# Value-output products spread over four steps, expert weights split a stage earlier, and the last two row sets transposed by TensorE, in a one-layer decoder kernel

## Chip, cores and metric

The kernel runs on one core of one Trainium2 chip. The metric is the device time of one execution in microseconds, the median of the runs. The engines are named as the profile names them: PE is TensorE, ACT ScalarE, DVE VectorE, POOL GpSimd, SP SyncE, whose queue starts the DMAs.

## What is computed

One decoder layer on x of 4 x 1024 x 512 (4096 rows of 512), float32, in three parts, each on a normalised x and added to x:

```python
x = x + mixer(layernorm(x))          # in_proj, grouped causal conv, gate, MLP, out_w
x = x + cross_attention(layernorm(x), ctx, mask)   # 8 heads, 64 keys a batch
x = x + ffn(layernorm(x))
# ffn: n = 4096 rows, E = 8 experts that share We and be, cap = n // E
probs = softmax(h @ Wg);  best = argmax(probs);  mask = one_hot(best)
gate = sum(probs * mask)
locations = cumsum(mask, axis=0) - 1          # runs over all 4096 rows, in order
mask = mask * (locations < cap)
out = gate * mask * (h @ We + be)
```

The running count `locations` makes the rows of the third part an ordered chain: each set of 128 rows needs the counts of all sets before it.

## The kernel before

All products are made of float16 pairs: a factor is split into a high part and a remainder, and `product3` (lines 65 to 73) issues three matmuls for each 128 x 128 piece. So each operand costs one ScalarE pass (the high part) and one VectorE pass (the remainder).

**First stage** (`a_pe`, `a_act`, `a_dve`, `a_pool`, `a_sp`). Eight tiles of 512 rows go through the mixer. Behind the last tile, `a_pe` makes the attention's weights out of the small matrices: K and V of the context (8 products of 12 matmuls), 4 bias products, 16 products M (Wq with K) and 16 value-output products (V with Wo, `VW_JOB`), 4 a batch, 3 matmuls each. Each product has one of eight PSUM banks in turn; ACT writes the high part (semaphore `p_hi`), DVE the remainder (`p_evac`). While the last tile's output is summed into x (`x1_part`, DVE, four of them), ACT has nothing to do.

**Last stage** (`b_pe` and so on). It goes through 32 sets of 128 rows, a software pipeline written out by hand: in iteration n each engine does, in a fixed order, its share of several sets. The set numbers are s = n-4 (scores), v = n-5 (transposes of the probabilities), p = n-6 (value product, x2, statistics), w = n-8 (router and experts), y = n-9 (running count, output). Per iteration and engine, in program order:

- PE: the first 3 matmuls of S(s), two small ones for the count of y (the *location* products, L1294 and L1295), the other 9 of S(s), four transposes of the probabilities of v (L1265, called T here: T0 to T31), the 12 matmuls of the value product of p (PV), the router product R of w (12 small matmuls) and the expert product WE of w (12).
- ACT: `gbe`(y), `prT` high (v), eight exponentials (s), `e` (w), `xn` and `x3hl` (p).
- DVE: the chain of y (`kv`, `gf`, `gk`, sum), `sc` and `mx` (s), `prT` remainder (v), the sum x2 (p), the router's chain up to the one-hot row `oh` (w), `ri` and `rw` (s), the statistics of p.
- POOL: `bias`, `seen` (y), the remainder of the rows `x3hl` (n-7), the `bo` addition (s), the `be` addition (y), `rs` and `nb` (p), the product `ex` (s).
- SP: loads, the two DMA transposes `x3T` of each row set (L1254), the stores.

So the chain of a set is: S, `sc`, `mx`, exponentials, `ri`, `rw`, `ex`, T, `prT`, PV, x2, statistics, `rs`, `nb`, `xn`, `x3hl`, DMA transpose, R and WE, `oh`, location product, output.

Two things are extra. The expert weights We and Wg are split into their pairs in iteration n = 6 (`split_weights`, s == 2) on ACT and DVE. And the rows of the eighth tile are normalised only here (`ROWS7`): statistics at s = 8 to 11, `normalise_x` on ACT at s = 12 to 15, `xt_lo_part` on POOL (L203) and `transpose_x` on SP (L183) at s = 13 to 16, these two ahead of the other work of their iteration.

## Time and profile before

| | us |
|---|---|
| median of 3 runs | 1304.22 (1304.0 to 1304.48) |
| the profiled execution | 1305.51 |
| its span | 1303.7 |
| PE busy | 1253.9 (96%) |
| DVE busy | 782.2 (60%) |
| ACT busy | 594.9 (46%) |
| POOL busy | 540.7 (41%) |

The span is cut into three parts by what PE does: weights and first tile from the start, the tiles of the first stage up to about 955 us, the small products up to 990 and the last stage from there. A timeline row gives the start, the duration, engine, line and operation, and in brackets the idle time of that engine before it and what ended it. "x16" with one duration is a merged row of 16 instructions. Matmuls are pipelined: one of 512 columns is listed with 0.38 us, but the next starts 0.216 us later. The granted clock is given as a share of 2.4 GHz, so 0.5 is 1.2 GHz.

### The profile page before, as it was taken

How to read it: one execution, taken by the hardware profiler on the slowest of the kernel's cores; microseconds unless marked ns; L12 is line 12 of the kernel's file. 1: busy time of each engine (PE TensorE's matmuls, PEld its weight loads, DVE VectorE, ACT ScalarE, POOL GpSimd, SP SyncE). 2: the span in 40 equal slices, each digit the busy share in tenths (PEclk: the TensorE clock that was granted, in tenths of full speed). 3: DMA queues.
4: the chain of work that ended last, by engine and by line, in shares of the span. 5: the costliest groups of instructions: out<-in, count | busy, mean ns of one | idle time of the engine just before them, and what ended most of it. 6: DMA issues, size and time to landing. Idle time of an engine off the chain costs nothing. (4 is left out here: it accounts for less than half of the span.)

```text
span 1303.7 us, 20146 instructions
## 1 busy us (share of the span) xinstructions
PE 1253.9 (96%) x6844; PEld 638.2 (49%) x6844; DVE 782.2 (60%) x1857; ACT 594.9 (46%) x1440; POOL 540.7 (41%) x515
## 2 busy tenths in 40 slices
PE   5999999999999999999999999999998799999996
PEld 1455455445545544554554455455453354445553
DVE  6766357536645743654684365466756577777774
ACT  5643244315325431532543253255266576766662
POOL 1424324504422440442343044234203587887774
PEclk9999999999999999999999999999999899999998
DMA  9700112113011211301121130124012343553332
GB/s 329 256 1 2 33 49 82 33 41 90 5 29 49 82 33 42 90 9 25 49 82 33 41 90 17 48 55 141 1 66 74 97 120 116 134 142 98 90 82 65
DMA packets 130181, 95.08 MB, mean 73 GB/s; under 512 B 108064, under 2 KB 108832, under 8 KB 126112
## 3 DMA queue, kind: packets, MB, share of 16 engines
q1 hardware_dynamic: 129216, 93.71, 25.3%
q8 instruction: 56, 0.92, 0.3%
q14 instruction: 45, 0.37, 0.1%
q10 hardware_dynamic: 864, 0.08, 0.0%
HBM read 44.48 MB, written 24.12 MB: 53 GB/s over the span
## 5 line engine op out<-in xcount | busy, mean ns | idle before, releaser
L70 PE MATMUL bank<-xT,in_w 128*128 128x512 f16 x512 | 194.2, 379 | 4.3 <-DVE work L933 2.7
L72 PE MATMUL bank<-xT,in_w 128*128 128x512 f16 x512 | 194.0, 379 | 0.0
L71 PE MATMUL bank<-xT,in_w 128*128 128x512 f16 x512 | 194.0, 379 | 0.0
L203 POOL TENSOR_TENSOR xn<-xn 128x512 f16<-128x512 f32 x64 | 74.0, 1161 | 164.2 <-ACT xn L199 164.2
L1109 POOL TENSOR_TENSOR hsum<-hsum,hh 128x512 f32<-128x512 f32 x48 | 61.1, 1274 | 164.5 <-DVE hh L968 164.5
L837 ACT ACTIVATE work<-bank 128x512 f16<-128x512 f32 x64 | 37.3, 583 | 160.1 <-PE bank L72 160.1
L859 ACT ACTIVATE hT<-hh 128x512 f16<-128x512 f32 x64 | 40.3, 630 | 142.6 <-DVE hh L968 142.6
L972 DVE SCALAR_TENSOR_TENSOR hT<-hh,hT 128x512 f16<-128x512 f32 x64 | 73.8, 1153 | 44.5 <-ACT hT L859 44.5
L70 PE MATMUL bank<-hT,conv_fc_w 128*128 128x512 f16 x256 | 97.0, 379 | 0.0
L71 PE MATMUL bank<-hT,conv_fc_w 128*128 128x512 f16 x256 | 97.0, 379 | 0.0
L72 PE MATMUL bank<-hT,conv_fc_w 128*128 128x512 f16 x256 | 97.0, 379 | 0.0
L70 PE MATMUL bank<-out_w,hT 128*128 128x512 f16 x256 | 97.0, 379 | 0.0
L71 PE MATMUL bank<-out_w,hT 128*128 128x512 f16 x256 | 97.0, 379 | 0.0
L72 PE MATMUL bank<-out_w,hT 128*128 128x512 f16 x256 | 97.0, 379 | 0.0
L196 ACT ACTIVATE xn<-xs,nb,rs 128x512 f32<-128x512 f32 x60 | 48.3, 805 | 105.2 <-DMA xT<-xn 78.1
L1348 ACT ACTIVATE ex<-sc,mx 128x64 f32<-128x64 f32 x256 | 85.3, 335 | 17.2 <-DVE mx L1470 17.2
L224 POOL TENSOR_TENSOR rs<-va,mhalf 128x4 f32<-128x4 f32 x16 | 16.3, 1020 | 169.4 <-DVE va L217 169.4
L1015 DVE SCALAR_TENSOR_TENSOR xs<-bank,xs 128x512 f32<-128x512 f32 x32 | 22.1, 692 | 104.3 <-PE bank L72 104.3
L1114 POOL TENSOR_TENSOR qsum<-qsum,sq 128x512 f32<-128x512 f32 x48 | 82.6, 1721 | 0.0
L70 PEld LDWEIGHTS bank<-xT,in_w 128*128 128x128 f16 x512 | 50.0, 98 | 64.1 <-DVE work L933 6.1
L72 PEld LDWEIGHTS bank<-xT,in_w 128*128 128x128 f16 x512 | 50.0, 98 | 60.5
L71 PEld LDWEIGHTS bank<-xT,in_w 128*128 128x128 f16 x512 | 50.0, 98 | 54.8
(259 smaller groups left out, 3176.4 us busy)
## 6 DMA issues: line engine op xcount, KB each, us to landing
xs<-in_x_dram SPq DMA_DIRECT2D x8, 1024.0 KB, 5.6
x_scratch<-xs SPq DMA_DIRECT2D x8, 1024.0 KB, 3.9
out_dram<-xs SPq DMA_DIRECT2D x32, 256.0 KB, 2.3
x2t_scratch<-mT SPq DMA_DIRECT2D x7, 1024.0 KB, 3.9
xs<-x_scratch SPq DMA_DIRECT2D x24, 256.0 KB, 3.1
xT<-x2t_scratch SPq DMA_DIRECT2D x4, 1024.0 KB, 5.1
x2T_odd<-x2t_scratch SPq DMA_DIRECT2D x3, 1024.0 KB, 6.6
stage<-in_fc_wT_dram SPq DMA_DIRECT2D x2, 1024.0 KB, 9.4
```

The lines of the kernel that those rows point to most:

```text
L70: pe.matmul(out, l_hi, r_hi, start=start and n == 0, stop=False)
L71: pe.matmul(out, l_hi, r_lo, start=False, stop=False)
L72: mm = pe.matmul(out, l_lo, r_hi, start=False, stop=stop and n == last)
L196: act.activation(xf[:, s % 2, :], rows[:, s, :], ACT.Identity, bias=nb[:, s:s + 1], scale=rs[:, s:s + 1]).then_inc(xn_done, 1)
L203: pool.tensor_tensor(xhl[:, s % 2, 1, :], xf[:, s % 2, :], xhl[:, s % 2, 0, :], ALU.subtract)\
L837: act.activation(cv[:, g % 2, 0:2, HALO:HALO + HALF], bank[0][:, :].rearrange("p (i q) -> p q i", q=2), ACT.Copy, scale=P_SCALE / (W_SCALE ...
L859: act.activation(hT[:, 0, q, :], hh[:, q % 2, :], ACT.Copy, scale=H_SCALE / (P_SCALE * W_SCALE)).then_inc(h_hi, 1)
L972: dve.scalar_tensor_tensor(hT[:, 1, g, :], hh[:, g % 2, :], H_SCALE / (P_SCALE * W_SCALE), hT[:, 0, g, :], ALU.mult, ALU.subtract).then_in ...
L1015: dve.scalar_tensor_tensor(xs[:, half, s, :], bank[OUT_BANK[s]][:, :], 1.0 / (H_SCALE * W_SCALE), xs[:, half, s, :], ALU.mult, ALU.add).th ...
L1109: pool.tensor_tensor(hsum[:, :], first_h, hh[:, g % 2, :], ALU.add)\
L1114: pool.tensor_tensor(qsum[:, :], first_q, sq[:, g % 2, :], ALU.add)\
L1348: e = act.activation(ex[:, s % 4, h, :], sc[:, s % 2, h, :], ACT.Exp, scale=-1.0, bias=mx[:, s % 2, h:h + 1], accum_out=su[:, s % 2, h:h + 1])
```

## The change

Seven edits, all at the two ends of the last stage:

1. The 16 value-output products leave the first stage. PE makes those of batch s behind S(s) in iterations s = 0 to 3 (`value_out`), in banks 0, 4, 5 and 7. ACT evicts two ahead of the exponentials of s and two behind them; DVE writes all four remainders behind `mx`(s), ahead of `prT`, x2 and `ri`.
2. S(0) waits for the M products only. R(0) and SP's load of `be` wait for all products, and with it all that SP issues in its loop.
3. The expert weights are split in the first stage: ACT after its attention weights, DVE behind the third and fourth `x1_part`, and the mask is computed behind the first. `wg_raw`, `x2T_odd` and the first rows are loaded earlier.
4. The buffers of the last stage are laid out in another order, so that those written early lie where the first stage is done.
5. POOL's `xt_lo_part` and SP's `transpose_x` for the eighth tile's rows move behind the `bo` addition and behind the `x3T` transposes of their iteration.
6. Where there is no S any more (v = 31), T31 goes behind the value product of set 30. For p = 30 and 31 the statistics come directly behind x2.
7. The normalised rows of the last two sets (30 and 31) are not transposed by DMA: PE transposes them in float32 into bank 4 (`rows3_T`), ACT and DVE write the pair from there (`rows3_hi`, `rows3_lo`); `x3hl` and POOL's remainder for them are gone.

```diff
sp.dma_start(we_raw[:, :, :], We.rearrange(kn, p=P)).then_inc(w_landed["we"], 16)
+            sp.dma_start(wg_raw[:, :, :], Wg.rearrange(kn, p=P)).then_inc(w_landed["wg"], 16)
...
-            pe.wait_ge(p_wlo, PIECES + 5)
-            pe.wait_ge(kv_lo, 2 * KD)
-            for b in range(B):
-                for c in range(PAIRS):
-                    product3(pe, slot(VW_JOB + PAIRS * b + c)[:, :],
-                             [(vbd[:, 0, c, b, :], vbd[:, 1, c, b, :], wo16[:, 0, c, :], wo16[:, 1, c, :])])\
-                        .then_inc(p_job, 1)
...
+            act.wait_ge(w_landed["we"], 16)
+            act.activation(we_w[:, 0, :, :], we_raw[:, :, :], ACT.Copy, scale=W_SCALE).then_inc(c_hi, 1)
+            act.wait_ge(w_landed["wg"], 16)
+            act.activation(wg_w[:, 0, :, :], wg_raw[:, :, :], ACT.Copy, scale=W_SCALE).then_inc(c_hi, 1)
...
-            for n in range(B * PAIRS):
-                act.wait_ge(p_job, VW_JOB + n + 1)
-                act.activation(vw_w[:, n // PAIRS, 0, n % PAIRS, :], att_bank(VW_JOB + n)[:, :],
-                               ACT.Copy, scale=1.0 / V_SCALE).then_inc(p_hi, 1)
...
+                    if last and s == 0:
+                        dve.tensor_scalar(maskb[:, :, :], masku[:, :, :], BIG, -BIG, ALU.mult, ALU.add).then_inc(c_mask, 1)
+                    if last and s >= 2:
+                        k = slice(2 * (s - 2), 2 * (s - 1))
+                        dve.wait_ge(c_hi, 1)
+                        dve.scalar_tensor_tensor(we_w[:, 1, k, :], we_raw[:, k, :], W_SCALE, we_w[:, 0, k, :],
+                                                 ALU.mult, ALU.subtract).then_inc(c_lo, 1)
...
+            dve.wait_ge(c_hi, 2)
+            dve.scalar_tensor_tensor(wg_w[:, 1, :, :], wg_raw[:, :, :], W_SCALE, wg_w[:, 0, :, :],
+                                     ALU.mult, ALU.subtract).then_inc(c_lo, 1)
...
+        S_B, PT_B, PV_B, T3_B = bank[1:5]
+        VW_BANK = (bank[0], bank[4], bank[5], bank[7])
...
+            sp.wait_ge(p_evac, ALL_JOBS)
+            sp.dma_start(be_row[:, :], be.partition_broadcast(P)).then_inc(w_landed["be"], 16)
...
-                if real(v):
+                if 0 <= v < BY_DMA:
...
+                q = s - ROWS7_AT - SUBS - 1
+                if 0 <= q < SUBS:
+                    transpose_x(sp, ROWS7, q, x2T_last)
...
+            def value_out(b):
+                for c in range(PAIRS):
+                    pe.wait_ge(p_evac, VW_JOB + (PAIRS * (b - 1) + c + 1 if b > 0 else 0))
+                    product3(pe, VW_BANK[c][:, :],
+                             [(vbd[:, 0, c, b, :], vbd[:, 1, c, b, :], wo16[:, 0, c, :], wo16[:, 1, c, :])])\
+                        .then_inc(p_job, 1)
+
+            def probs_T(v):
+                pe.wait_ge(pr_done, v + 1)
+                at_least(pe, pt_lo, v)
+                transpose4(PT_B, ex[:, v % 4, :, :].rearrange("p h n -> p (h n)"), pt_tr)
+
+            def rows3_T(w):
+                pe.wait_ge(xn3_done, w + 1)
+                at_least(pe, t3_lo, w - BY_DMA)
+                transpose4(T3_B, xn3[:, w % 2, :], t3_tr)
...
-                        pe.wait_ge(p_evac, VW_JOB + 9)
+                        pe.wait_ge(p_evac, VW_JOB)
+                        pe.wait_ge(p_wlo, PIECES + 5)
+                        pe.wait_ge(kv_lo, 2 * KD)
...
+                if 0 <= s < B:
+                    value_out(s)
+                if real(v) and real(s):
+                    probs_T(v)
                 if real(p):
+                    if p == 0:
+                        pe.wait_ge(p_evac, VW_JOB + PAIRS)
                     pe.wait_ge(pt_lo, p + 1)
                     at_least(pe, x2_done, p)
                     product3(pe, PV_B[:, :], pairs(prT[:, p % 2], vw_w[:, p // BSUBS], range(PAIRS)))\
                         .then_inc(pv_done, 1)
...
+                if real(v) and not real(s):
+                    probs_T(v)
+                if w == BY_DMA - 1:
+                    rows3_T(BY_DMA)
                 if real(w):
                     x3 = x3T[:, w % 2]
                     if w == 0:
-                        pe.wait_ge(c_lo, 2)
-                    pe.wait_ge(x3_landed[w % 2], 32 * (w // 2 + 1))
+                        pe.wait_ge(c_lo, 3)
+                        pe.wait_ge(p_evac, ALL_JOBS)
+                    if w < BY_DMA:
+                        pe.wait_ge(x3_landed[w % 2], 32 * (w // 2 + 1))
+                    else:
+                        pe.wait_ge(t3_lo, w - BY_DMA + 1)
...
+                    if w == BY_DMA:
+                        rows3_T(BY_DMA + 1)
...
+            def value_out_hi(n):
+                act.wait_ge(p_job, VW_JOB + n + 1)
+                act.activation(vw_w[:, n // PAIRS, 0, n % PAIRS, :], VW_BANK[n % PAIRS][:, :],
+                               ACT.Copy, scale=1.0 / V_SCALE).then_inc(p_hi, 1)
+
+            def rows3_hi(w):
+                act.wait_ge(t3_tr, w - BY_DMA + 1)
+                act.wait_ge(we_done, w - 1)
+                act.activation(x3T[:, w % 2, 0], T3_B[:, :].rearrange("p (k n) -> p k n", k=KD), ACT.Copy)\
+                   .then_inc(t3_hi, 1)
...
+                if 0 <= s < B:
+                    for c in range(2):
+                        value_out_hi(PAIRS * s + c)
...
+                if 0 <= s < B:
+                    for c in range(2, PAIRS):
+                        value_out_hi(PAIRS * s + c)
+                if w == BY_DMA - 1:
+                    rows3_hi(BY_DMA)
...
+                if w == BY_DMA:
+                    rows3_hi(BY_DMA + 1)
...
-                q = s - ROWS7_AT - SUBS - 1
-                if 0 <= q < SUBS:
-                    xt_lo_part(pool, ROWS7, q)
+                if t == 0:
+                    pool.wait_ge(p_evac, M_JOB)
+                    pool.wait_ge(kv_lo, 2 * KD)
...
+                q = s - ROWS7_AT - SUBS - 1
+                if 0 <= q < SUBS:
+                    xt_lo_part(pool, ROWS7, q)
...
+            def rows3_lo(w):
+                dve.wait_ge(t3_hi, w - BY_DMA + 1)
+                dve.tensor_tensor(x3T[:, w % 2, 1], T3_B[:, :].rearrange("p (k n) -> p k n", k=KD), x3T[:, w % 2, 0],
+                                  ALU.subtract).then_inc(t3_lo, 1)
...
+                if 0 <= s < B:
+                    for c in range(PAIRS):
+                        value_out_lo(PAIRS * s + c)
...
+                if real(p) and p >= BY_DMA:
+                    rows3_stats(p)
+                if w == BY_DMA - 1:
+                    rows3_lo(BY_DMA)
```

ACT at the start of the last stage; `conv_fc_w<-bank` is the eviction of a value-output product, `in_w<-bank` that of an M product, `ex` the exponentials. Before:

```order
L913 ACTIVATE in_w<-bank6 128x4x128 [waits p_job]
L917 ACTIVATE conv_fc_w<-bank1 128x512 [waits p_job]
L917 ACTIVATE conv_fc_w<-bank7 128x512 [waits p_job]
L917 ACTIVATE conv_fc_w<-bank2 128x512 [waits p_job]
L917 ACTIVATE conv_fc_w<-bank3 128x512 [waits p_job]
L917 ACTIVATE conv_fc_w<-bank0 128x512 [waits p_job]
```

Now, the whole of set 0 and the head of set 1:

```order
L910 ACTIVATE in_w<-bank6 128x4x128 [waits p_job]
L1353 ACTIVATE conv_fc_w<-bank0 128x512 [waits p_job]
L1353 ACTIVATE conv_fc_w<-bank4 128x512 [waits p_job]
L1383 ACT_TABLE_LOAD
L1383 ACTIVATE ex,su<-sc,mx 128x64 [waits mx_done]
L1383 ACTIVATE ex,su<-sc,mx 128x64 x7
L1353 ACTIVATE conv_fc_w<-bank5 128x512 [waits p_job]
L1353 ACTIVATE conv_fc_w<-bank7 128x512 [waits p_job]
L1373 ACTIVATE prT<-bank2 128x512 [waits pt_tr]
L1353 ACTIVATE conv_fc_w<-bank0 128x512 [waits p_job]
L1353 ACTIVATE conv_fc_w<-bank4 128x512 [waits p_job]
```

The sixteen evictions in a row are now four an iteration, around the exponentials; the table load stands behind the first two of them, where it stood behind all sixteen.

POOL in the last iteration with a remainder of the eighth tile (L203). Before:

```order
L1421 TENSOR_TENSOR ex<-ex,rw 128x512 [waits rw_done]
L203 TENSOR_TENSOR xn<-xn 128x512 [waits xh_done]
L1386 TENSOR_TENSOR bias<-stage,maskb 128x512 [waits sc_done]
L1393 TENSOR_TENSOR seen<-seen,oh 128x8 [waits seen_done,loc_done]
L1396 TENSOR_TENSOR x3hl<-xn3,x3hl 128x512 [waits x3_hi]
L1404 TENSOR_TENSOR xs<-xs,bo_row 128x512 [waits x1_landed0]
L1409 TENSOR_TENSOR xs<-xs,gbe 128x512 [waits y_done,gbe_done]
```

Now:

```order
L1466 TENSOR_TENSOR ex<-ex,rw 128x512 [waits rw_done]
L1428 TENSOR_TENSOR bias<-stage,maskb 128x512 [waits sc_done]
L1435 TENSOR_TENSOR seen<-seen,oh 128x8 [waits seen_done,loc_done]
L1438 TENSOR_TENSOR x3hl<-xn3,x3hl 128x512 [waits x3_hi]
L1446 TENSOR_TENSOR xs<-xs,bo_row 128x512 [waits x1_landed0]
L203 TENSOR_TENSOR xn<-xn 128x512 [waits xh_done]
L1454 TENSOR_TENSOR xs<-xs,gbe 128x512 [waits y_done,gbe_done]
```

The remainder went from the second to the sixth place of the iteration.

DVE in the iterations n = 37 and 38, at the end of the kernel, with the change; `xs<-bank3` is x2 of set 31, bank 6 holds the router's product, bank 4 the transposed rows:

```order
L1540 SCALAR_TENSOR_TENSOR xs<-bank3,xs 128x512 [waits bo_done,pv_done]
L1486 BN_STATS bn3<-xs 128x6 [waits x2_done]
L56 MEMSET pad_dve 128x1 [waits bn3_done]
L1489 BN_AGGR mv3<-bn3 128x2
L1492 TENSOR_SCALAR nm3<-mv3 128x1 [waits nb3_done,mv3_done]
L1493 TENSOR_SCALAR va3<-mv3 128x1
L1498 TENSOR_TENSOR x3T<-bank4,x3T 128x512 [waits t3_hi]
L1547 TENSOR_REDUCE lm<-bank6 128x1 [waits r_done]
L1550 TENSOR_SCALAR nl<-lm 128x1 [waits den_done,lm_done]
L1551 SCALAR_TENSOR_TENSOR eqp<-bank6,lm,prio 128x8
L1554 TENSOR_REDUCE pm<-eqp 128x1 [waits eqp_done]
L1559 TENSOR_SCALAR oh<-eqp,pm 128x8 [waits kept_done,seen_done,loc_done,pm_done]
```

Before, the router's chain stood between x2 and the statistics, and there was no L1498.

## Rows read from the trace of the kernel before

**Rows 1.** TensorE's waits over the whole span: releaser, us in total, times, longest
```profile
PE bank L1265 <- POOL ex L1421: 14.2, 10, 2.6
...
PE bank L70 <- DMA x3T<-x3hl: 4.5, 2, 2.9
```

**Rows 2.** TensorE's timeline, transposes of T0 to T4, T30, T31: start us, us, instruction
```profile
999.39 0.80 PE L1265 MATMUL bank<-ident,ex 128*128 128x128 f32 x4 [2.46 <-POOL ex L1421]
...
1005.15 0.66 PE L1265 MATMUL bank<-ident,ex 128*128 128x128 f32 x4 [0.85 <-POOL ex L1421]
...
1012.62 0.66 PE L1265 MATMUL bank<-ident,ex 128*128 128x128 f32 x4 [1.63 <-POOL ex L1421]
...
1026.02 0.66 PE L1265 MATMUL bank<-ident,ex 128*128 128x128 f32 x4 [2.63 <-POOL ex L1421]
...
1036.32 0.60 PE L1265 MATMUL bank<-ident,ex 128*128 128x128 f32 x4
...
1264.50 0.60 PE L1265 MATMUL bank<-ident,ex 128*128 128x128 f32 x4
...
1272.66 1.04 PE L1265 MATMUL bank<-ident,ex 128*128 128x128 f32 x4 [2.04 <-POOL ex L1421]
```

**Rows 3.** ScalarE's timeline: end of the first stage, start of the last
```profile
957.12 0.47 ACT L898 ACTIVATE sq<-bank,bkv 128x256 f32<-128x256 f32 x1 [13.78 <-PE bank L72]
...
979.80 10.31 ACT L917 ACTIVATE conv_fc_w<-bank 128x512 f16<-128x512 f32 x16
...
990.13 1.28 ACT L1348 ACT_TABLE_LOAD   x1
...
1005.84 0.60 ACT L1341 ACTIVATE prT<-bank 128x512 f16<-128x512 f32 x1 [2.37 <-PE bank L1265]
...
1006.34 0.34 ACT L1348 ACTIVATE ex<-sc,mx 128x64 f32<-128x64 f32 x1
```

**Rows 4.** VectorE's timeline, the same two places
```profile
955.73 0.69 DVE L1015 SCALAR_TENSOR_TENSOR xs<-bank,xs 128x512 f32<-128x512 f32 x1 [1.90 <-PE bank L72]
...
980.43 10.40 DVE L1088 SCALAR_TENSOR_TENSOR conv_fc_w<-bank,conv_fc_w 128x512 f16<-128x512 f32 x16
...
1009.12 0.20 DVE L1498 RECIPROCAL ri<-su 128x8 f32<-128x8 f32 x1
...
1014.91 3.37 DVE L1435 SCALAR_TENSOR_TENSOR we_w<-we_raw,we_w 128x2048 f16<-128x2048 f32 x1 [4.26 <-ACT we_w L1326]
```

**Rows 5.** Timeline of all engines, one of the four slow steps
```profile
1114.07 0.81 ACT L1363 ACTIVATE xn<-xs,nb,rs 128x512 f32<-128x512 f32 x1 [3.01 <-POOL nb L1417]
...
1116.99 1.17 POOL L203 TENSOR_TENSOR xn<-xn 128x512 f16<-128x512 f32 x1 [1.96 <-ACT xn L199]
...
1119.50 1.16 POOL L1396 TENSOR_TENSOR x3hl<-xn,x3hl 128x512 f16<-128x512 f32 x1
...
1119.95 0.73 DVE L1494 TENSOR_SCALAR oh<-eqp,pm 128x8 bf16<-128x8 f32 x1
...
1120.56 0.26 ACT L1356 ACTIVATE e<-bank,nl 128x8 f32<-128x8 f32 x1
...
1120.93 0.98 DVE L1502 TENSOR_SCALAR rw<-ri,attends 128x8 f32<-128x8 f32 x1
...
1123.07 0.55 POOL L1415 TENSOR_TENSOR rs<-va,mhalf 128x1 f32<-128x1 f32 x1
...
1123.92 0.81 ACT L1363 ACTIVATE xn<-xs,nb,rs 128x512 f32<-128x512 f32 x1 [3.01 <-POOL nb L1417]
```

**Rows 6.** Timeline of all engines, the end of the last stage
```profile
1293.64 0.19 PE L70 MATMUL bank<-wg_w,x3T 128*128 128x8 f16 x1 [2.87 <-DMA x3T<-x3hl]
...
1297.91 0.17 PE L1295 MATMUL bank<-seen,ones_b 128*128 128x8 bf16 x1
```

**Rows 7.** Busy us of PE, PEld, DVE, ACT, POOL; then PEclk, DMA share, GB/s
```profile
1024.00:1034.40 10.40, 8.38 (x46) 3.93 (x47) 4.87 (x19) 5.04 (x21) 5.65 (x7) 0.84 0.15 35
...
1272.60:1277.40 4.80, 4.74 (x16) 2.33 (x17) 0.69 (x1) 1.73 (x3) 2.54 (x4) 0.64 0.25 49
```

116 lines of the change are left out of this document (46 added, 70 removed).

## The prediction

> **What bounds the kernel now.** I read four views, in this order. First TensorE's waits over the whole span [rows 1]: it waits 14.2 us for the GpSimd product that ends the probabilities (`ex`) and 4.5 us for DMA transposes (`x3T`), little against 1303.7 us, and most of it lies in the last stage. Second, when TensorE starts the four transposes of each set of 128 tokens in that stage, T0 to T31 [rows 2]. From T4 on the steps are 8.56 us apart and TensorE has no idle time before them, so TensorE bounds the middle and nothing off it counts there. Three places stand out. The start: T0 at 999.39, T1 5.76 later, T2 7.47, T3 13.4, T4 10.3 us. The four steps behind T12: 9.85 us each (ScalarE's `xn` to the next, 1114.07 to 1123.92 [rows 5]). The end: T31 is 8.16 us behind T30 after 2.04 us of idle, and the span goes on for 31 us behind it. Third, ScalarE's and VectorE's timelines at the start [rows 3, 4]: the last thing before the stage is 16 value-output products, which both engines split in 10.4 us (0.65 each) with nothing else going on. Fourth, all engines in one of the slow steps and in the end [rows 5, 6], and the granted clock [rows 7].
>
> The sum is made against the span of 1303.7 us. The profiled run took 1305.51 and the median of the runs is 1304.22, so I take the sum off the median.
>
> **First stage.** The expert weights' split (ScalarE 1.9, VectorE 3.37 us [rows 4]) moves to where both engines wait for TensorE: ScalarE is idle 13.78 us before the first K eviction at 957.12 [rows 3], VectorE 1.90 before each of the four x1 sums [rows 4]. `We` is issued at 945.4 and takes 5.1 us, so ScalarE is done by about 952.6. VectorE's two halves of 1.7 fit behind the third x1 sum (953.83 to 955.5, next due 955.73) and the fourth (956.4 to 958.1, then 0.18 for `wg`; its next work, the first K remainder, needs ScalarE's eviction of 957.12 and two writes behind it). The mask (1.2 us) fits behind the first. Cost nought; without that cover it would be up to 3.4 us.
>
> **Start of the last stage.** The first score product S0 now waits for the split of the 16 M products alone, 980.45, where the value-output group starts now [rows 4]. Durations, all [rows 3, 4]: a product of 3 matmuls 0.65 us; a ScalarE eviction 0.50 from start to start; a VectorE one 0.62 to 0.65; eight exponentials 2.78 until `ri` starts (1006.34 to 1009.12); `ri` and `rw` 0.24 each; GpSimd's `ex` 1.04.
> S0 runs 980.5 to 983.1, `sc` and `mx` end at 984.7. ScalarE evicts two value-output products until 985.2, and only then loads the exponential's table, since it stands before the first exponential: 1.28 us [rows 3], which lay in an idle time before and is now on the path. Exponentials 986.4, two more evictions behind them until 990.2. VectorE has its four remainders ahead of `ri`, so `ri` starts at 990.95 and not at 989.2. With `rw` and `ex`, **T0 starts at 992.65** (before 999.39).
> From there a step is ScalarE's and VectorE's, not TensorE's. T to `prT` 0.69, `prT` 0.50, two evictions 1.0, exponentials 2.7, two evictions 1.1, the last remainder 0.65, `prT`'s remainder 0.6, `ri`, `rw` and `ex` 1.7: **T1 at 1001.7**. From T2 on the residual sum (0.65) and the statistics with `rs` and `nb` (1.0 and 0.85, about 1.9, as from `rw`'s end to `rs` and from `rs` to `xn` [rows 5]) come in too, 11.4 us a step: **T2 at 1013.1, T3 at 1024.6**. Before, the same chains without the four products were 5.76 and 7.47, and T3's 13.4 held the weights' split. So the lead of 6.7 us at T0 is 3.5 at T1, -0.5 at T2 and 1.4 at T3: the 10.4 us taken away come back as about 3.9 us in each of three steps, plus table and queue order, and the split's removal gives 5 to 6.
> Behind T3 TensorE takes over. Before, T3 to T4 took 10.3 and not 8.56 us: the clock granted in 1024.0 to 1034.4 is 0.84, that is part of it at 1.2 GHz in place of 2.4, behind 2.63 us of idle [rows 2, 7]. In my walk TensorE idles at least 3.6 us before T3, so I leave that loss of 1.7 us in. `x3T` of the first tokens waits on SyncE for all 16 products (1019.9) and is wanted at 1027.7: issued 1020.5, 2.5 us of issue and about 1.3 more, behind `be`'s load, still in time. **Gain at the start 1.4 us**; bounds -1 (each T a little slower at 1.2 GHz, `x3T` a little late) and 3.1 (the clock holds behind T3).
>
> The Trainium skill (ScalarE: Activation LUTs, What ACT_TABLE_LOAD costs) gives 2.66 us for a switch, a drain included, against 1.28 for the row here. By the page the gain at the start would be 0. By the row it is 1.4, and in the trace ScalarE stands idle behind the load, so a drain cannot be seen in it.
>
> **Steps T12 to T16.** The eighth tile's normalisation adds two ScalarE operations and one GpSimd remainder (1.17 us). GpSimd has the remainder at the head of its step and idles 1.96 us until ScalarE has done it [rows 5]; the rest of GpSimd's queue, 7.9 us, runs without a gap into `rs`. With the remainder behind the `bo` addition its input is 1.8 us old and the idle goes. What is late next is the loop `nb` - ScalarE (`xn` to the end of the exponentials, 1114.07 to 1120.56, 6.5) - `ri`, `rw` and statistics (2.5 until `rs` at 1123.07, less the 0.75 that `rw` is held, 1.75) - `rs`, `nb` 0.85: 9.1 us. One thing lengthens it. VectorE's small `oh` and `rw` take 0.73 and 0.98 us here, where a GpSimd instruction is running (`oh` ends at 1120.68, GpSimd's `x3hl` at 1120.66), against 0.23 in the steady steps with GpSimd idle [rows 5]. In the new order `oh` comes 6.7 us behind `rs`, and the `yb` addition runs there from 6.6 to 7.9: `ri` slips to 7.9, and the period is 9.53. Against 9.85 that is 0.32 in each of four steps: **gain 1.3 us**; bounds 0.4, and 2.8 (9.15 us, if `oh` gets in ahead).
>
> **The end.** With the value products of set 30 (PV30) ahead of T31, TensorE does not idle 2.04 us and then run at 1.2 GHz (0.64 granted in 1272.6 to 1277.4 [rows 7]): PV30 270.5 to 273.1 (times from here less 1000), T31 there, the router and expert products of row set 28 until 276.4. Then VectorE is late: `prT`'s remainder 274.4, x2 of set 30 at 275.0, its statistics, now ahead of the router's maximum, until 276.8, `oh` of 28 at 277.5 to 277.7. TensorE's location product 28 at 277.8, PV31 until 280.4, the row transposes of set 30, router and experts of 29 until 283.8. x2 of 31 at 280.6, statistics, the split of the transposed rows 282.4 to 283.05, `oh` of 29 at 283.95; location 29; the router of 30 waits for `kept` of 29 (284.4); the row transposes of set 31 (their `xn3` ends 284.55); experts of 30 until 287.85; location 30; router of 31 at 288.35; experts of 31 until 291.3; location 31 at **291.3, before 1297.91** [rows 6]. The chain behind it, 5.8 us to the end of the span, is the same. **Gain 6.6 us**: of it 2.9 is the wait for the last DMA transpose [rows 6]; the rest, 3.7, is T31's new place and the two slow-clock stretches that go, about 1.5 each less what VectorE takes back. The added work is 8 transposes and two splits of about 0.65 on each engine, in the gaps VectorE leaves. Bounds: 4.5 (both ends of VectorE's chain stretched by GpSimd, or one slow-clock stretch of 1.5) and 7.
>
> The skill's page on TensorE (TensorE: Matmul & The Clock Gate, Part 4: PE-mode transpose) says a transpose doesn't count as activity for the clock. By it the clock could fall at the row transposes and cost the 1.5 us above. In the trace four transposes a step stand in 230 us of 8.56 us steps (T4 to T30), which neither shows nor excludes it.
>
> **Sum.** 1.4 + 1.3 + 6.6 = 9.3 us: 1304.2 - 9.3 = **1295.0 us**. Bounds of the terms together: -1 + 0.4 + 4.5 = 3.9 and 3.1 + 2.8 + 7 = 12.9, that is 1300.3 and 1291.3.
>
> **Rivals.**
> (a) The start is better than I walk it: the clock holds behind T3 and `oh` gets in ahead: 3.1 + 2.8 + 6.6 = 12.5 us, 1291.7. For it: T4 to T30 never fall. Against it: the gaps before T3 (2.63 us) and T31 (2.04) were both followed by a slow stretch [rows 2, 7].
> (b) The wait is only exchanged at the end: rows come through VectorE's queue instead of the DMA, where x2, statistics, split and router chain stand one behind another. If `xn3` of 30 and 31 come no earlier than the DMA's rows did, less its 2.9 us, the end gives 2.5 to 4 and the sum 5.5: 1298.7. For it: VectorE is the late engine in all of my walk.
> (c) **Slower**: TensorE runs at 1.2 GHz through the whole start, since it now idles in every step. A step's own work, S, four products, T and PV, is 8.2 us at 2.4 GHz and 16.4 at 1.2, against chains of 9.0, 11.5 and 11.5. T0 then comes 2.6 later, T1 2.2, T2 4.9, T4 6.5: 16.2 us against the 9.3 gained, 1311. It decides from about 60% of the start at the low clock. Against it: the slow stretches were short, 0.84 and 0.64 granted over 10.4 and 4.8 us, and T4 to T30 follow the first at full rate [rows 2, 7]. The skill's page on TensorE (Part 1, What's actually happening) holds that throttled is the default and activity releases it, which is this rival's rule; the trace shows both directions but no stretch so long.
> (d) The change does little: the start loses what the end gains, as value products keep ScalarE and `x3T` waits for SyncE: -4 at the start, 1304 to 1300 in all.
>
> **Chances.** Forecast 0.60, (a) 0.14, (b) 0.16, (c) 0.03, (d) 0.07. The range takes in the forecast's bounds, (a) and most of (b): 1291.0 to 1300.0. A measurement of this kernel tells apart about 0.2%, 2.6 us. Faster by more than that: 0.93; within: 0.04, from (d); slower: 0.03.
>
> **What would show it.** Of the changed profile: the first K eviction still within 0.3 us of 957.1; T0 near 992.7, T1 1001.7, T2 1013, T3 1024.6, T4 10 us behind T3; a table load of 1.28 us directly before the first exponential; four steps of 9.5 us (9.15 if `oh` is not held, 9.85 if GpSimd still waits); no wait of TensorE for `x3T` at the end, and 26 to 28 us from T30 to the last location product (before 33.4). I am wrong if T3 lies behind 1026, or if TensorE waits for `x3T` in the first steps.

## The result, and the profile after

The changed kernel takes **1299.17 us** (median of 6 runs, 1295.85 to 1299.66) against 1304.35 for the kernel before in the same comparison: 5.2 us between the medians. The ratio of the two kernels in that comparison is 0.9949, 95% interval 0.9930 to 0.9969, which is 6.7 us less (4.0 to 9.1). Forecast were 1295.0 us and 9.3 us less, with a range from 1291.0 to 1300.0. In a second comparison, with 6 more runs of the changed kernel, its median is 1296.52 (1295.55 to 1299.07) and the ratio 0.9914 (0.9896 to 0.9933), 11.2 us less; the kernel before moved too, from 1304.35 to 1306.58. Why one kernel gives two such medians is the main thing to learn here.

The profiled execution took 1299.66 us, with a span of 1297.9 (before 1303.7). TensorE's waits over the whole span, as [rows 1]:

```profile
PE bank L1263 <- POOL ex L1466: 12.0, 9, 4.3
PE bank L70 <- DVE work L925: 2.7, 1, 2.7
...
PE bank L1311 <- DVE oh L1559: 1.5, 2, 1.3
```

The wait for `ex` is 12.0 us (14.2), and no wait for `x3T` is left. TensorE's timeline, transposes of T0 to T4 and T31, as [rows 2]:

```profile
995.44 0.66 PE L1263 MATMUL bank<-ident,ex 128*128 128x128 f32 x4 [0.63 <-POOL ex L1466]
...
1004.29 0.66 PE L1263 MATMUL bank<-ident,ex 128*128 128x128 f32 x4 [1.22 <-POOL ex L1466]
...
1015.59 1.12 PE L1263 MATMUL bank<-ident,ex 128*128 128x128 f32 x4 [2.87 <-POOL ex L1466]
...
1027.34 1.11 PE L1263 MATMUL bank<-ident,ex 128*128 128x128 f32 x4 [4.30 <-POOL ex L1466]
...
1038.51 0.60 PE L1263 MATMUL bank<-ident,ex 128*128 128x128 f32 x4
...
1273.74 0.60 PE L1263 MATMUL bank<-ident,ex 128*128 128x128 f32 x4
```

T0 is 4.0 us earlier than before, T1 0.9 earlier, T2 3.0 later, T3 1.3 and T4 2.2 later. T31 follows T30 (1265.18) after 8.56 us without idle. ScalarE's timeline at the same place, as [rows 3]:

```profile
953.46 1.91 ACT L884 ACTIVATE we_w<-we_raw 128x2048 f16<-128x2048 f32 x1 [7.34 <-DMA we_raw<-in_We_dram]
...
959.91 0.47 ACT L895 ACTIVATE sq<-bank,bkv 128x256 f32<-128x256 f32 x1 [4.41 <-PE bank L72]
...
988.03 1.28 ACT L1383 ACT_TABLE_LOAD   x1
...
989.33 0.35 ACT L1383 ACTIVATE ex<-sc,mx 128x64 f32<-128x64 f32 x1
```

The split of `We` stands in ScalarE's idle time. The table is loaded in 1.28 us, and the first exponential starts 0.02 us behind it. But the first K eviction is at 959.91 instead of 957.12: **the stage that the change hardly touches ended 2.8 us later.**

Cut into parts, each from one fixed instruction to another, the difference of the spans (-5.8 us) is this:

| part | before | after | difference |
|---|---|---|---|
| start to the first K eviction (K) | 957.12 | 959.91 | +2.79 |
| K to T4 | 79.20 | 78.60 | -0.60 |
| T4 to T12 | 68.92 | 69.01 | +0.09 |
| T12 to T16 | 39.38 | 37.77 | -1.61 |
| T16 to T30 | 119.88 | 119.89 | +0.01 |
| T30 to the last location product | 33.41 | 27.16 | -6.25 |
| from there to the end | 5.79 | 5.56 | -0.23 |

So behind K the change is worth 8.6 us.

Where the 2.79 us arose is seen in TensorE's timeline at 512 us, when the fifth tile begins. Of the kernel before:

```profile
512.37 0.39 PE L70 MATMUL bank<-xT,in_w 128*128 128x512 f16 x1 [2.69 <-DVE work L933]
512.60 0.38 PE L71 MATMUL bank<-xT,in_w 128*128 128x512 f16 x1
512.81 0.38 PE L72 MATMUL bank<-xT,in_w 128*128 128x512 f16 x1
```

And of the changed kernel:

```profile
513.47 0.39 PE L70 MATMUL bank<-xT,in_w 128*128 128x512 f16 x1 [2.67 <-DVE work L925]
513.70 0.58 PE L71 MATMUL bank<-xT,in_w 128*128 128x512 f16 x1
514.06 0.63 PE L72 MATMUL bank<-xT,in_w 128*128 128x512 f16 x1
```

The idle time is the same (2.69 and 2.67 us), and so is the code. Before, the matmuls behind it are 0.216 us apart; after, eight of them are 0.427 us apart, TensorE at 1.2 instead of 2.4 GHz, which costs 1.7 us. The same happens at 56.3 us, behind an idle time of 1.97 us (before 1.65, with no fall behind it): 1.7 us more. TensorE had come 0.6 us earlier to that place, so 2.8 us remain. I call such a stretch a fall.

One of the four slow steps, timelines of GpSimd, VectorE and ScalarE, as [rows 5]:

```profile
1120.60 1.16 POOL L203 TENSOR_TENSOR xn<-xn 128x512 f16<-128x512 f32 x1
...
1121.72 1.27 POOL L1454 TENSOR_TENSOR xs<-xs,gbe 128x512 f32<-128x512 f32 x1
...
1121.83 1.19 DVE L1559 TENSOR_SCALAR oh<-eqp,pm 128x8 bf16<-128x8 f32 x1
...
1125.39 0.81 ACT L1404 ACTIVATE xn<-xs,nb,rs 128x512 f32<-128x512 f32 x1 [2.61 <-POOL nb L1462]
```

GpSimd's remainder (L203) no longer waits. `oh` takes 1.19 us, until the `yb` addition (L1454) is through, so `ri` comes late, and `xn` comes 9.45 us behind the one before (1115.94).

The end, TensorE's timeline, as [rows 6], and the windows of it, as [rows 7]:

```profile
1278.52 0.17 PE L1311 MATMUL bank<-oh,tri 128*128 128x8 bf16 x1 [1.28 <-DVE oh L1559]
...
1292.34 0.17 PE L1312 MATMUL bank<-seen,ones_b 128*128 128x8 bf16 x1
```

```profile
1270.00:1280.00 10.00, 8.71 (x57) 4.36 (x56) 6.91 (x31) 4.48 (x9) 5.24 (x9) 1.00 0.28 81
1280.00:1292.00 12.00, 11.05 (x90) 5.94 (x89) 9.45 (x37) 4.35 (x12) 4.93 (x7) 1.00 0.11 44
```

One wait of 1.28 us for VectorE's `oh` of row set 28 is there, and the clock (the 1.00 behind the busy times) holds throughout.

How much the end gains depends on the clock of the kernel it is compared with. The old end has two falls in the profile before; in start_only (below), which keeps the old end, the first of them did not come:

```profile
1274.59 0.66 PE L1263 MATMUL bank<-ident,ex 128*128 128x128 f32 x4 [2.05 <-POOL ex L1464]
```

T31 waits as long there as before (2.04 us), the clock behind it stays at 1.00, and the end takes 32.12 us. So of the 6.25 us, 1.3 are a fall that comes in one execution and not in another, and 5.0 us are left.

### The profile page after: what moved, and what is told of

Its sections match the earlier page's. It is cut to its first block and busy times, and to the rows that moved or that the text cites. A ratio compares the mean times of both kernels' runs of the same rounds, so it can differ in the third digit from the quotient of the medians.

```text
span 1297.9 us, 20161 instructions
## 1 busy us (share of the span) xinstructions
PE 1253.9 (97%) x6852; PEld 638.7 (49%) x6852; DVE 778.2 (60%) x1860; ACT 593.3 (46%) x1440; POOL 538.5 (41%) x513
## 5 line engine op out<-in xcount | busy, mean ns | idle before, releaser
L203 POOL TENSOR_TENSOR xn<-xn 128x512 f16<-128x512 f32 x64 | 74.0, 1162 | 158.0 <-ACT xn L199 158.0
```

What stands on the lines that cost most here:

```text
L203: pool.tensor_tensor(xhl[:, s % 2, 1, :], xf[:, s % 2, :], xhl[:, s % 2, 0, :], ALU.subtract)\
```

## Experiments

The table gives the same marks for every profile. "512" says whether the clock fell behind the idle time at 512 us, "56" the same for 56 us; "end" is T30 to the last location product. table_early, fill_start, late_table and before_again have one run each, so for them the marks count and not the time:

| kernel | K | 56 / 512 | K to T0 | K to T4 | T3 to T4 | T12 to T16 | end | time of it |
|---|---|---|---|---|---|---|---|---|
| before | 957.12 | no / no | 42.27 | 79.20 | 10.30 | 39.38 | 33.41 | 1305.51 |
| before_again | 957.03 | no / no | 42.27 | 79.26 | 10.30 | 39.36 | 33.37 | 1305.40 |
| after | 959.91 | yes / yes | 35.53 | 78.60 | 11.17 | 37.77 | 27.16 | 1299.66 |
| after_again | 956.65 | no / no | 35.54 | 78.66 | 11.27 | 37.72 | 27.16 | 1296.38 |
| start_only | 959.65 | no / yes | 35.54 | 78.48 | 11.04 | 39.39 | 32.12 | 1305.88 |
| end_only | 960.08 | yes / yes | 42.28 | 79.47 | 10.29 | 39.36 | 27.23 | 1303.19 |
| order_only | 956.58 | no / no | 42.28 | 79.49 | 10.30 | 37.78 | 33.75 | 1304.01 |
| ri_first | 959.01 | no / yes | 34.75 | 71.83 | 10.30 | 37.69 | 27.23 | 1291.98 |
| table_early | 957.13 | no / no | 34.11 | 76.23 | 10.71 | 37.74 | 27.23 | 1294.54 |
| fill_start | 959.63 | no / yes | 35.53 | 75.57 | 8.61 | 37.70 | 27.14 | 1296.24 |
| unrolled | 954.84 | no / no idle | 35.53 | 76.98 | 10.04 | 37.70 | 27.14 | 1294.37 |
| late_table | 957.47 | no / no | 32.10 | 69.11 | 12.67 | 37.75 | 27.15 | 1287.74 |
| best | 955.24 | no / no idle | 32.11 | 66.76 | 10.32 | 37.75 | 27.15 | 1283.05 |
| best2 | 954.66 | no / no idle | 32.10 | 64.99 | 8.56 | 37.73 | 27.16 | 1282.39 |

### The changed kernel once more (after_again)

> The changed kernel, unaltered, once more. In its profile the first stage ended 2.8 us later than before (first K eviction 959.91, before 957.12), though nothing on that path was changed: TensorE's granted clock fell behind two idle times, at 56.3 and at 513.7 us, and eight matmuls stood 0.427 instead of 0.216 us apart each time, 1.7 us each. Theory A, the falls are this execution's and not the change's: the same two idle times (1.7 to 2.0 us at 54 and 2.7 us at 510) come again, with none, one or two falls behind them, so the first K eviction lies at about 956.5, 958.2 or 959.9, and single runs of this kernel stand in groups 1.7 us apart, at 1295.9, 1297.6 and 1299.3. Theory B, the change moves the first stage (program, buffers): 959.9 within 0.3 again, and all runs within 0.5 us of 1299.2. Both: from the first K eviction to T4 78.6 us, from T4 on as in the profile, with 37.8 us from T12 to T16 and 32.7 from T30 to the end.

K at 956.65 and a span of 1294.6. TensorE's timeline at the same place:

```profile
511.92 0.39 PE L70 MATMUL bank<-xT,in_w 128*128 128x512 f16 x1 [2.39 <-DVE work L925]
512.14 0.38 PE L71 MATMUL bank<-xT,in_w 128*128 128x512 f16 x1
```

The idle time is there (2.39 us), no fall behind it, and everything from K on is as in the first profile to 0.1 us. That is theory A. The runs don't stand in three clean groups: of all 12, six lie at 1295.55 to 1296.82 and six at 1298.47 to 1299.66, none between, 3 us apart in the middle. The first K evictions of all profiles with this loop lie so too, at 956.6 to 957.5 or 959.0 to 960.1.

The profiles show more of an order than theory A has. Near 28 us TensorE runs at 1.2 GHz in every profile, and it is back at 2.4 GHz at 29.1 us in some and as late as 32.0 us in others. The later it is back, the later TensorE starts the fifth tile at 512 us: 511.85 to 512.70 us where it is back by 31.0, 512.88 to 513.25 where it is back at 31.1 to 32.0, and 513.47 and 513.67 in the two profiles with the fall at 56 us. The fall at 512 us came in all five profiles that start this tile at 512.88 or later, and in none of the six that start it at 512.70 or earlier; the length of the idle time doesn't sort them (2.23 to 2.67 us with a fall, 2.31 to 2.69 without). At 56 us the two falls stand behind the two longest idle times, 1.97 and 1.99 us against 1.24 to 1.90. So there are two groups and not three: an execution that is late at 512 us loses another 1.7 us there. Why the clock is back late, and why the late ones fall, no run shows.

### The start, the end and the queue order alone

start_only is the changed kernel without edits 5 to 7:

```diff
-        BY_DMA = NSUB - 2
+        BY_DMA = NSUB + 9
...
-                if real(v) and real(s):
+                if real(v):
                     probs_T(v)
...
-                if real(v) and not real(s):
-                    probs_T(v)
```

(and `xt_lo_part`, `transpose_x` back at the head of the iteration.)

> The changed kernel with edits 5, 6 and 7 undone: only the start of the last stage is new (value-output products spread, weights split and mask in the first stage, buffers laid out anew). From the first K eviction to T4 78.6 us (before 79.2, after 78.6). T12 to T16 39.4 us as before, T30 to the end 39.2 as before. Forecast of the prediction: 1.4 us faster than before, 1302.8. By the trace of after, with the stage's start measured from the first K eviction: 0.6 us faster, 1303.6, plus 1.7 us for each fall of the clock in the first stage (theory A: 1303.6, 1305.3 or 1307.0; theory B, that the new layout moves the first stage: 1306.4 in all runs, first K eviction at 959.9).

K to T4 78.48, T12 to T16 39.39. The end, expected as before, is 1.3 us shorter, for want of one fall. The ratio is 0.9983 (0.9970 to 0.9996): 2.2 us less, with an interval that holds the 0.6 of the trace and the 1.4 of the forecast.

end_only is the kernel before with edits 6 and 7, order_only the kernel before with edit 5:

```diff
-                if real(v):
+                if real(v) and real(s):
                     probs_T(v)
...
+                if real(v) and not real(s):
+                    probs_T(v)
+                if w == BY_DMA - 1:
+                    rows3_T(BY_DMA)
```

> The kernel before with edits 6 and 7 alone (T31 behind the value product of set 30, statistics of the last two sets directly behind x2, their rows transposed by TensorE). T30 to the end of the span 32.7 us instead of 39.2, so 6.5 us less: 1297.8. The start (first K eviction to T4 79.2 us) and T12 to T16 (39.4) as before. Rival (b) of the prediction, that the wait is only exchanged: 2.5 to 4 us, 1300.2 to 1301.8. Theory A on the first stage: first K eviction at 957.1 plus 1.7 for each fall, in this kernel as in any other; theory B: 957.1, since the program and the buffers up to there are those of before.

TensorE's timeline of end_only, at 513 us and at the last location product:

```profile
513.67 0.40 PE L70 MATMUL bank<-xT,in_w 128*128 128x512 f16 x1 [2.47 <-DVE work L933]
513.90 0.60 PE L71 MATMUL bank<-xT,in_w 128*128 128x512 f16 x1
...
1294.92 0.17 PE L1309 MATMUL bank<-seen,ones_b 128*128 128x8 bf16 x1
```

The end takes 27.23 us, as in the changed kernel. Both falls are there, with program and buffers of the kernel before up to that place: theory B is out. The ratio is 0.9944 (0.9926 to 0.9962), 7.3 us less; forecast for this part 6.6.

```diff
-                q = s - ROWS7_AT - SUBS - 1
-                if 0 <= q < SUBS:
-                    xt_lo_part(pool, ROWS7, q)
                 if real(t):
...
                     pool.tensor_tensor(r, r, bo_row[:, :], ALU.add).then_inc(bo_done, 1)
+                q = s - ROWS7_AT - SUBS - 1
+                if 0 <= q < SUBS:
+                    xt_lo_part(pool, ROWS7, q)
```

(`transpose_x` on SyncE moves likewise.)

> The kernel before with edit 5 alone (GpSimd's remainder of the eighth tile's rows behind the bo addition, SyncE's transposes of them behind those of x3T). T12 to T16 37.8 instead of 39.4 us, a period of 9.44 instead of 9.85: 1.6 us less, 1302.6 (prediction 1.3). Everything else as before. Rival: the transposes of the first quarter, issued later, hold the scores of the eighth tile (S28), then the step of T27 or T28 is longer than 8.56 and the gain is smaller. Theory A on the first stage: first K eviction at 957.1 plus 1.7 for each fall; theory B: 957.1.

T12 to T16 takes 37.78 us, a period of 9.44. The steps of T27 and T28 are 8.56, so nothing waits for the later transposes. The ratio is 0.9978 (0.9965 to 0.9992): 2.9 us less, an interval from 1.0 to 4.6. By the ratios the three parts sum to 0.95% less, and the whole change measured 0.5 and 0.9%: they add up as far as such runs can tell.

### What sets the steps of the start (ri_first, table_early, fill_start)

```diff
-                    for c in range(PAIRS):
+                    for c in range(2):
                         value_out_lo(PAIRS * s + c)
...
                     dve.tensor_scalar(rw[:, s % 2, :], ri[:, :], attends[:, s:s + 1], None,
                                       ALU.mult).then_inc(rw_done, 1)
+                if 0 <= s < B:
+                    for c in range(2, PAIRS):
+                        value_out_lo(PAIRS * s + c)
```

> The changed kernel with one more edit: VectorE writes only the first two value-output remainders of a batch behind mx; the other two, whose evictions ScalarE does behind the exponentials, come behind ri and rw instead of ahead of them. Theory C: the four steps of the start are set by VectorE's program order, in which ri waits for those two remainders (and with them for two ScalarE evictions, together 1.7 to 2 us a step), not by ScalarE or TensorE. Then, from the first K eviction, T0 comes 1.7 us earlier (33.8 instead of 35.5), and the steps T0 to T1, T1 to T2, T2 to T3 are 8.4 to 9.3 us (8.85, 11.3, 11.75 in the changed kernel), T4 at 70 to 73 us instead of 78.6: 5 to 8 us less, 1290 to 1293. Rival D: the steps are TensorE's at its low clock (S 2.6, four products 2.6, T 0.56, PV 2.6 us at 2.4 GHz, which is 8.4, and up to twice that at 1.2 GHz): then T1 to T3 stay above 10.5 us and the gain is 2 us, T0's alone.

Ratio 0.9885 (0.9861 to 0.9910); K to T4 71.83, 6.8 us less than in the changed kernel: VectorE's program order it was (theory C). But T0 came only 0.8 us earlier and not 1.7: ahead of it in TensorE's order stand the products of batch 1, whose third waits 0.79 us for bank 5 until 33.4 us behind K, here as in the changed kernel. T1 is 7.40 us behind T0, and T1 to T3 stand 9.7 apart. Timelines of VectorE and GpSimd behind T1 show why:

```profile
1006.03 0.20 DVE L1565 RECIPROCAL ri<-su 128x8 f32<-128x8 f32 x1 [0.63 <-ACT ex L1383]
1006.27 0.23 DVE L1569 TENSOR_SCALAR rw<-ri,attends 128x8 f32<-128x8 f32 x1
1006.51 1.29 DVE L1480 SCALAR_TENSOR_TENSOR conv_fc_w<-bank,conv_fc_w 128x512 f16<-128x512 f32 x2
...
1008.95 0.56 POOL L1460 TENSOR_TENSOR rs<-va,mhalf 128x1 f32<-128x1 f32 x1 [6.28 <-DVE va L1493]
...
1009.73 1.04 POOL L1466 TENSOR_TENSOR ex<-ex,rw 128x512 f32<-128x512 f32 x1
```

`rw` is ready at 1006.5, but GpSimd has `rs` and `nb` ahead of `ex`, and these wait for statistics that stand behind the two remainders: `ex` starts 3.2 us late.

```diff
+            act.wait_ge(p_evac, VW_JOB)
+            act.activation(R_B, ident[:, 0:E], ACT.Exp)
             for n in range(STEPS):
```

> The changed kernel with one small exponential of 8 values on ScalarE ahead of the last stage, behind the wait for the M products and so in ScalarE's idle time, so that the exponential table is loaded there. In the changed kernel its load (1.28 us) stands between the second value-output eviction and the first exponential. If it is on the path, T0 comes 1.0 to 1.3 us earlier (34.3 instead of 35.5 us behind the first K eviction), T1 to T4 at the same distances behind it (8.85, 11.3, 11.75, 11.2), and the whole is 1.2 us less. Rival: sc and mx, or VectorE's remainders behind them, set the exponentials' start or ri, and T0 moves by under 0.4 us.

ScalarE's timeline:

```profile
979.79 1.28 ACT L1363 ACT_TABLE_LOAD   x1
...
985.14 0.34 ACT L1386 ACTIVATE ex<-sc,mx 128x64 f32<-128x64 f32 x1
```

The load lies in idle time, and T0 comes 1.43 us earlier (34.11): it was on the path, at slightly more than its own 1.28 us. T3 to T4 is 10.71: the low clock covered less of it.

```diff
                 if 0 <= s < B:
                     value_out(s)
+                if 0 <= v < B:
+                    for _ in range((0, 4, 11, 17)[v]):
+                        pe.matmul(bank[6][:, :], rows[:, 0, 0, :], m_w[:, 0, 0, 0, :], start=True, stop=True)
```

> The changed kernel with 4, 11 and 17 more matmuls of 512 columns on TensorE (into a bank that nobody reads) ahead of T1, T2 and T3, 0.9, 2.4 and 3.7 us at 2.4 GHz, in the idle times of 1.2, 2.9 and 4.3 us that TensorE has there. Theory: the falls of the granted clock in the start come from these idle times. Then the clock stays at 1.00 from 1010 to 1035 us, T3 to T4 takes 8.6 to 9.0 us instead of 11.2, and T1 to T3 keep their distances: 2.3 us less. Rival: the falls have another cause (the fp32 transposes, or the short products); then T3 to T4 stays at 11 and the steps before it get longer by what the added matmuls take at the low clock.

TensorE's T3 and T4, and the windows around them (PEclk is the third number from the right):

```profile
1026.59 0.66 PE L1263 MATMUL bank<-ident,ex 128*128 128x128 f32 x4 [1.79 <-POOL ex L1469]
...
1035.20 0.60 PE L1263 MATMUL bank<-ident,ex 128*128 128x128 f32 x4
```

```profile
1010.00:1020.00 10.00, 9.51 (x47) 4.41 (x45) 5.79 (x15) 5.46 (x21) 5.31 (x6) 1.00 0.00 0
1020.00:1030.00 10.00, 8.21 (x52) 3.93 (x50) 5.91 (x15) 5.32 (x20) 5.21 (x6) 1.00 0.64 185
1030.00:1035.00 5.00, 5.00 (x31) 2.28 (x28) 3.97 (x19) 2.06 (x8) 2.09 (x5) 1.00 0.94 211
```

With 32 matmuls more, all for nothing, K to T4 is **3.0 us shorter** in this one profile: the clock holds, T3 to T4 takes 8.61 us and T2 to T3 11.30 instead of 11.75. The float32 transposes and the short products are still there, so it is not they that bring the falls.

### The idle time at 512 us (unrolled)

```diff
-            with pe.Fori(1, B - 1) as b:
+            for b in range(1, B - 1):
```

(the same on the other four engines.)

> The changed kernel with the four loops over the two middle batches of the first stage (one for each engine) written out instead. At the loop's second pass TensorE idles 2.7 us (510.6 to 513.3 us), behind 4.5 us in which VectorE waits for nothing but its own next instruction, and the clock falls behind that idle time in some executions (1.7 us). Theory E: the idle time is the jump back. Then it is gone, with the falls behind it: 2.4 us less in every execution, 4.1 in those that fell; first K eviction at 954.2, or 955.9 with the fall at 56 us. Rival: the idle time is the fetch of code that is not there yet, and longer code moves it or makes more of them: no gain, or a loss.

ScalarE's first K eviction, and the windows around the place:

```profile
954.84 0.47 ACT L895 ACTIVATE sq<-bank,bkv 128x256 f32<-128x256 f32 x1 [4.20 <-PE bank L72]
```

```profile
505.00:510.00 5.00, 5.00 (x25) 2.29 (x24) 3.35 (x14) 1.29 (x3) 1.22 (x2) 1.00 0.51 210
510.00:515.00 5.00, 5.00 (x25) 2.28 (x24) 1.42 (x7) 3.22 (x6) 1.15 (x1) 1.00 0.04 10
```

TensorE is busy throughout, the clock is 1.00, K is at 954.84. Ratio 0.9907 (0.9885 to 0.9928), with four runs within 0.9 us. Against the second comparison of the changed kernel, 1294.46 to 1296.52, it is 2.1 us, and in the trace 1.8 to 5.1 us at K. The fairest pair is late_table and best2 (below), where the clock is back at 31.0 and 31.1 us: K at 957.47 and 954.66, 2.8 us. So the jump back costs TensorE 2.2 to 2.7 us of idle time in each of the 11 profiles that have it, and in five of them a fall behind it (theory E). What in the jump takes the time, no run shows. One thing I can't explain: the four runs took 2.1 to 3.4 us more than their spans (1291.0 to 1291.7), where it is 1.7 to 2.1 us in the other kernels; by the spans the gain is 3.3 us.

### A version with all of it (late_table, best, best2)

late_table has the four products behind PV on TensorE, all evictions behind the exponentials, all remainders behind the statistics, and the early table load; best has the loops written out besides.

```diff
+                if 0 <= s < B:
+                    value_out(s)
                 if real(v) and not real(s):
...
-                    for c in range(2, PAIRS):
+                    for c in range(PAIRS):
                         value_out_hi(PAIRS * s + c)
...
                     rows3_stats(p)
+                if 0 <= s < B:
+                    for c in range(PAIRS):
+                        value_out_lo(PAIRS * s + c)
```

> The changed kernel with the value-output work behind everything else in each of its four iterations: TensorE makes the four products behind T and PV, ScalarE evicts all four behind the exponentials, VectorE writes all four remainders behind ri, rw and the statistics; the exponential table is loaded ahead of the stage by one small exponential; the small buffers lie 300 bytes elsewhere so that the row sums do not fall on the V factors. Theory F, from the run with ri first: there T1 to T3 were 9.7 us apart because GpSimd's ex waits for rs and nb, and these for statistics that stand behind two remainders (rw at 1006.3, rs at 1008.95, ex at 1009.7). With the remainders behind the statistics the loop is 7.4 us and TensorE's own work, 8.4 us (T 0.56, PV, four products and S 2.6 each), bounds it. Distances from the first K eviction: T0 32.0 us (changed kernel 35.5), T1 5.6 behind T0, T2 and T3 8.4 apart, T4 8.6, so T4 at 63 us instead of 78.6: 15 us less than the changed kernel with no fall, 1280 to 1281, and no fall of the clock in the start, since TensorE idles nowhere over 1 us. Rival: ScalarE's or VectorE's work of a step is over 9 us (VectorE: sc, mx, prT, x2, ri, rw, statistics, four remainders, about 6.5 us; ScalarE 7.2), or the added products come late for the first value product; then T2 and T3 stay 9 to 10 apart and the gain is 11 to 12 us.

T0 at 32.10 as expected. T1 is 7.1 behind it, not 5.6: `sc` and `mx` of set 1 stand behind the four remainders of batch 0, which I had not walked. T2 8.96 and T3 8.27 are near TensorE's own work. T3 to T4, expected at 8.6, is 12.67: a new wait, of R0 for `x3T`, 2.27 us, and behind it a fall:

```profile
1020.00:1025.00 5.00, 5.00 (x19) 1.95 (x17) 2.26 (x15) 1.80 (x4) 2.61 (x4) 0.66 1.11 356
```

> The same with the five loops over the two middle batches written out, as in the run that did this alone (there 2.9 us less up to the first K eviction, and no idle time at 510 us behind which the clock could fall). Both gains together: 1277.5 us, 27 us less than before, with single runs no more than 2 us apart. If the two gains share a cause (the clock), the sum is smaller: 1280.

1283.05 us (1281.76 to 1286.99, 5 runs), ratio 0.9820 (0.9798 to 0.9842), not the 1277.5 hoped for, and with single runs 5.2 us apart where 2 were expected. 3.8 us of it are the same two places, T1 and T4 (K to T4 66.76, expected 63.0). Timelines of VectorE, SyncE and TensorE:

```profile
1009.45 2.48 DVE L1480 SCALAR_TENSOR_TENSOR conv_fc_w<-bank,conv_fc_w 128x512 f16<-128x512 f32 x4
...
1011.95 0.33 SPq L1228 DMA_DIRECT2D be_row<-in_be_dram  x1
1012.33 2.50 SPq L1249 DMA_TRANSPOSE x3T<-x3hl  x2
...
1016.48 0.17 PE L70 MATMUL bank<-wg_w,x3T 128*128 128x8 f16 x1 [1.60 <-DMA x3T<-x3hl]
```

`x3hl` of row set 0 was ready at 1005.7, but SyncE waited with `be` for the last of the value-output remainders.

```diff
-            sp.wait_ge(p_evac, ALL_JOBS)
-            sp.dma_start(be_row[:, :], be.partition_broadcast(P)).then_inc(w_landed["be"], 16)
...
                           .then_inc(x3_landed[v % 2], 16)
+                if v == 0:
+                    sp.wait_ge(p_evac, ALL_JOBS)
+                    sp.dma_start(be_row[:, :], be.partition_broadcast(P)).then_inc(w_landed["be"], 16)
```

> The version with late value-output work and written-out loops, and SyncE's wait for all value-output remainders with the load of be put behind the first two x3T transposes. In the run without this, x3T of the first row set was ready to go at 1005.7 us (GpSimd's remainder of x3hl) and was issued at 1012.33, behind be, whose wait ended with the last remainder at 1011.9; TensorE then waited 1.6 to 2.3 us for it ahead of R0, and in one of the two profiles the clock fell behind that wait. Theory G: the exchanged wait is that queue order. Then x3T is issued at about 1006 us, R0 does not wait, T3 to T4 is 8.6 to 8.9 us (10.3 and 12.7 in the two profiles), and T4 lies 65.2 us or less behind the first K eviction (66.8 and 69.1): 1281.3 us, 1.7 less than that version, or more where it fell. Rival: R0 also waits for something else (the router's weights, R0's wait for all products, ended at 1011.9), then T3 to T4 stays above 10.

T3 to T4 is 8.56, as theory G says, and T4 at 64.99. But T4 to T5 is 10.29: the wait has moved on by one set. Timelines of SyncE and TensorE, and the windows (DMA share is the number before the last):

```profile
1005.15 2.50 SPq L1247 DMA_TRANSPOSE x3T<-x3hl  x2
...
1011.80 0.37 SPq L1234 DMA_DIRECT2D xT<-x2t_scratch  x1
1012.21 0.43 SPq L1237 DMA_DIRECT2D we_raw<-x_scratch  x1
...
1024.39 0.18 PE L70 MATMUL bank<-wg_w,x3T 128*128 128x8 f16 x1 [1.56 <-DMA x3T<-x3hl]
```

```profile
1016.00:1020.00 4.00, 4.00 (x24) 2.04 (x23) 2.70 (x13) 1.74 (x3) 2.54 (x4) 1.00 1.27 368
1020.00:1024.00 4.00, 2.84 (x15) 1.15 (x13) 2.52 (x4) 3.58 (x18) 4.00 (x5) 1.00 1.09 101
```

`x3T` of set 1 is issued at 1013.2, right behind two loads of 1024 KB each, and lands 9.6 to 9.9 us later (in best the pair of set 0, issued ahead of these loads, took 2.8 to 3.6, and the pair of set 1, behind them too, 7.2 to 7.9), while the DMA engines are full (share 1.09 to 1.27). K to T5 is 75.28 us, in best 75.32: **nothing gained**, the queue order and the loads bind one after the other. Its 1280.73 us (1280.07 to 1282.39, ratio 0.9802, 0.9781 to 0.9824) is the lowest median, 1.8 to 2.2% below the kernel before, but not told apart from best.

### The kernel before once more

> The kernel before, unaltered, for a second profile. Theory A: its time is made of the same parts as in the first profile (first K eviction to T4 79.2 to 79.5 us, T12 to T16 39.4, T30 to the last location product 32.1 to 33.8) and of falls of the clock that come or don't behind the idle times at 56, 512, 1000, 1020, 1272 and 1293 us, each worth 1 to 1.7 us; the first K eviction at 956.6, 958.3 or 960. So its total may lie anywhere from 1302 to 1308. Theory B (the first stage of this program always takes the same): 957.1 within 0.3 again.

The same to 0.1 us in every part, with the same falls. So this doesn't tell A from B for this kernel by itself (K lies where both put it); the other profiles do.

## Why the prediction was right, and where not

Behind K the change gives 8.6 us against 9.3 forecast: two of the three terms came out within 0.3 us, the start gave 0.6 in place of 1.4. But the sum has no term for the first stage, and there 2.8 us were lost in the first profile. That the first median, 1299.17, is still inside the range is partly luck: the range was made for other errors, and 0.8 us of it were left. And by the prediction's own sign ("I am wrong if T3 lies behind 1026") the first profile fails, with T3 at 1027.34. Without the 2.8 us it is 1024.55, as walked, and in after_again T3 lies at 1024.04: the sign was tied to a start that wanders.

- **The end: right.** Forecast 6.6, measured 6.25 to the last location product and 0.23 behind it; the new end takes 27.14 to 27.23 us in all ten profiles that have it. 1.3 of it hang on a fall in the kernel before (start_only's old end: 32.12 us). The forecast of 26 to 28 us held, and so did T31 without idle, the late VectorE (one wait of 1.28 us for `oh` of 28), and no wait for `x3T`. Rival (b), 2.5 to 4, fell. By the Trainium skill (TensorE: Matmul & The Clock Gate, Part 4: PE-mode transpose) the row transposes could have cost 1.5 us of clock; the windows show 1.00 throughout.
- **T12 to T16: right, for its reason.** Forecast 1.3 from a period of 9.53, measured 1.6 from 9.44. The remainder no longer waits, and `oh` is held by the `yb` addition, as walked. The Trainium skill (SBUF — State Buffer, Who interferes with whom) says that a VectorE instruction with two inputs in SBUF contends with a GpSimd one that reads SBUF. `oh`, which reads `eqp` and the per-partition scalar `pm`, took 1.19 us beside the `yb` addition and 0.23 with GpSimd idle; that agrees if such a scalar counts as an input, which the section doesn't say.
- **T0 to T3, counted from K: right to 0.3 us.** Walked 35.53, 44.6, 56.0 and 67.5; measured 35.53, 44.38, 55.68 and 67.43. The table load stood on the path at 1.28 us. By the Trainium skill (ScalarE: Activation LUTs, What ACT_TABLE_LOAD costs) it would have been 2.66 and the gain nought; the exponential 0.02 us behind the load and the 1.43 us won back in table_early speak for the row.
- **T3 to T4: mis-sized.** I left "that loss of 1.7 us in" from the trace before; it was 2.6 (11.17 less 8.56), since the low clock began at T3 itself (the transposes took 1.11 us) and not three matmuls behind it. Another fall, behind T2, cost 0.4, hidden in my walk's too long steps. So the start gave 0.6 instead of 1.4. That the falls come from the idle times is shown by fill_start (one profile); without them the start would have gained 3.6 us, half a microsecond beyond my upper bound of 3.1.
- **"The first K eviction still within 0.3 us of 957.1": wrong**, 959.91. This is the step that failed in the first profile. I took the granted clock of unchanged code as fixed. It is not: it fell in 2 of 14 profiles at 56 us and in 5 of 11 at 512 us, in kernels with the old and the new last stage alike. The gap between 9.3 forecast and 5.8 in the profile is this 2.8, 0.8 at the start, 0.1 at the end and 0.1 between, less 0.3 won at T12 to T16. Compare profiles with like falls in the first stage, before_again and after_again: 1305.40 to 1296.38 is 9.0 us, 8.6 of it behind K.
- **The other rivals.** (c), the low clock through the whole start, did not come: K to T4 is 78.6, not the 94 that it gives (77.8 and 16.2 more). (d) put the loss down to `x3T` and the value products keeping ScalarE; TensorE has no wait for `x3T` in the first steps. (a) needed the clock to hold behind T3.

**Open.** Single runs of the kernel before reach 1307 to 1310.5 us, while both its profiled runs took 1305.4 to 1305.5; where the slower ones lose up to 5 us was not seen in any profile. The mean granted clock recorded with each run goes down as its time goes up, 0.992 at 1304.0 us, 0.988 to 0.990 at 1306.6 to 1307.4 and 0.987 at 1310; 0.5% of 1304 us is 6.5 us (an estimate from these shares), so a lower clock can account for all of it. K also varies by up to 0.9 us without any fall (956.58 to 957.47), with the instant at which the clock is back from its first low stretch, 29.2 to 31.0 us.

## What to carry over

Read a small change against marks inside the trace, part by part, and not against the whole time: here the parts in which the clock holds repeat to 0.1 us while the end of the first stage wanders by 3.5 us on code that nobody touched. Work that is spread into a pipeline's idle times must stand behind everything on each engine that the loop waits for, in every queue of the loop, the statistics and the loads too; in this kernel that was worth 9.5 to 11.9 us up to T5, the early table load's 1.4 included, more than the 8.6 of the change itself. And an idle time of 2 to 3 us on TensorE can cost more than itself.

## What the runs showed of the hardware

- An idle time of TensorE of 2.0 to 2.7 us is followed by a stretch at 1.2 GHz in some executions and not in others of the same program: eight matmuls of 512 columns at 0.427 us in place of 0.216, 1.7 us. The Trainium skill (TensorE: Matmul & The Clock Gate, Part 1) says that the number of slow matmuls at the start of one kernel varies between runs. These runs agree, and show it in the middle of a kernel as well.
- 32 useless matmuls in idle times of 1.2 to 4.3 us made K to T4 3.0 us shorter (75.57 against 78.60 us, one profile).
- A loop's jump back left VectorE 4.5 us without an instruction and TensorE 2.2 to 2.7 us idle; written out, both are gone.
- Two DMA transposes issued behind two loads of 1 MB landed 7.2 to 7.9 us (best) and 9.6 to 9.9 us (best2) after their issue, the pair issued ahead of such loads after 2.8 to 3.6 and 2.4 to 2.5 us.
